# Expert blocks of 256 rows in a routed feed-forward kernel, with the up weights as the stationary operand

## The chip, the cores and the metric

The kernel runs on one core of a Trainium2 chip. The metric is the device time of one execution, in microseconds (us), lower is better. The core has a matrix engine (TensorE, PE in the profile; PEld are its weight loads), VectorE (DVE), ScalarE (ACT), GpSimd (POOL) and SyncE (SP, which here only issues transfers).

## The reference, cut to what matters

```python
# x: (128 graphs, 64 nodes, 256), so T = 8192 tokens of 256
x = x + gnn(layernorm(x), adj, W, a)          # graph attention, then elu
xf = layernorm(x).reshape(-1, 256)
logits = xf @ gate_w.T                        # 8 experts
topk_w, idx = top_k(logits, 2); topk_w = softmax(topk_w)
comb = zeros((8192, 8)).at[arange(8192)[:, None], idx].add(topk_w)
h  = silu(einsum('td,ehd->teh', xf, w1))      # w1: 8 x 512 x 256 (up)
eo = einsum('teh,edh->ted', h, w2)            # w2: 8 x 256 x 512 (down)
routed = einsum('te,ted->td', comb, eo)
shared = silu(xf @ sg_gate.T) * (xf @ sg_up.T) @ sg_down.T
out = x + routed + shared
```

All of it is float32. Only the two experts of each token have a weight, so 16,384 token rows go through one expert each.

## The kernel before, in words

The kernel has three stages with a barrier between them: `part_a`, `part_b`, `part_c`.

`part_a` walks over 16 groups of 512 tokens. It does the graph attention and both norms, chooses the experts, and GpSimd scatters each normed row into the region of its expert in device memory (`regions`, line 345). When all groups are done VectorE works out tables that say for each block of rows where it starts (`tile_row`), where its expert's weights start (`tile_exp`) and how many experts must have been split by then (`tile_num`, lines 744 to 781). SyncE pads each region's end with zero rows (line 290). Its last transfers also bring the raw weights of the first two experts into `w_raw` (line 285).

`part_b`, the expert stage, is the stage that changes. It runs over NB = 136 blocks of 128 rows, a fixed number (16,384 / 128, and one more for each expert). Every product of float32 values is made as three products in the format fp32r: a value is split into a high part (a copy to fp32r, written by ScalarE or GpSimd) and a low part (the value less the high part, by VectorE or GpSimd), and TensorE adds high x high, low x high and high x low. A matmul here loads a stationary operand of 128x128 and streams a moving operand past it. The weights of all eight experts, up and down, are split once, by GpSimd in the first 50 us of the stage (lines 878 to 890; the first expert by ScalarE and VectorE), and stay on chip as `w_hi` and `w_lo`.

All engines run the same software pipeline: `body(j, slot)` does the steps of several blocks at once, in an order written out by hand, four bodies unrolled in a loop. For TensorE, body j is:

- the up product of block j (line 996): 6 matmuls, the tokens (`xT_hi`, `xT_lo`, 128x128) stationary, 512 columns of weights moving;
- four transposes of the hidden values of block j-1 (line 1004), as the up product leaves tokens in the partitions and the down product wants hidden units there;
- two transposes of the rows of block j+1 (line 1011);
- the down product of block j-2 (line 1020): 12 matmuls of 256 moving columns.

ScalarE does the silu of block j (line 903), the high part of the transposed rows (907) and of the transposed hidden values (912). VectorE does the low parts (954, 958) and copies block j-2's result to `y_sb` (964). SyncE loads the rows of block j+3 (851) and stores the result of block j-2 after it has waited for the copy (863). Each of `rows` (4), `xT`, `hid`, `hT`, `ps_H`, `ps_HT`, `ps_Y` and `y_sb` (2 each) has several buffers. VectorE also makes eight small tables for the last stage during the last four bodies. An engine takes its instructions strictly in the order written, so one that waits holds up all that stand behind it on that engine.

`part_c` does the shared expert for each group of 512 tokens, gathers the two expert rows of each token from `expert_rows` and stores the output. It begins when all engines have left the expert stage.

Of the kernel before, what the change touches and what calls it, by code (L numbers as in the profile page):

```python
# [16 lines left out]
ALU = mybir.AluOpType  # L17
# [50 lines left out]
def gat_moe(nc, x, adj, W, a, gate_wT, experts, shared, out):  # L68
# [10 lines left out]
    REG = T + P  # L79
    NB = 2 * T // P + E  # L80
# [5 lines left out]
    y_dram = nc.dram_tensor("expert_rows", [NB * P, D], F32, kind="Internal").ap()  # L86

    with ExitStack() as top:
# [7 lines left out]
        w_raw = keep("w_raw", [P, 2, 2 * WC])  # L96
        w_first = (sem("w_first_even"), sem("w_first_odd"))
# [6 lines left out]
        tile_num = keep("tile_num", [P, NB], I32)  # L104
        row_of = keep("row_of", [P, NG, 2 * GT], U32)
# [12 lines left out]
def part_a(nc, top, sem, v):  # L118
    x, adj, W, a, gate_wT = v["x"], v["adj"], v["W"], v["a"], v["gate_wT"]
    T, D, N, E, KD, GT, TG, NG = (v[k] for k in ("T", "D", "N", "E", "KD", "GT", "TG", "NG"))  # L120
    REG, NB, WC = v["REG"], v["NB"], v["WC"]
    ST_L, ST_OH, ST_POS, ST = v["ST_L"], v["ST_OH"], v["ST_POS"], v["ST"]
    ident, stash_all, tile_row, tile_exp = v["ident"], v["stash_all"], v["tile_row"], v["tile_exp"]
    tile_num, row_of, weight_of = v["tile_num"], v["row_of"], v["weight_of"]
    w_raw, w_first, experts, offset = v["w_raw"], v["w_first"], v["experts"], v["offset"]
# [3 lines left out]
    with ExitStack() as ctx:  # L129
# [18 lines left out]
        jrow128 = sb("jrow128", [P, NB])  # L148
        zero_rows = sb("zero_rows", [P, D])
# [102 lines left out]
        def _(sp):  # L252
# [31 lines left out]
            for e in range(2):  # L284
                sp.dma_start(w_raw[:, e], experts[:, e]).then_inc(w_first[e], 16)

            sp.wait_ge(S["pad_ready"], 1)
            for e in range(E):
                first = sp.value_load(pad_row[0:1, e:e + 1], min_val=0, max_val=E * REG - P)
                sp.dma_start(regions[bass.ds(first, P), :], zero_rows[:]).then_inc(S["padded"], 16)  # L290
# [234 lines left out]
        def _(dve):  # L525
# [11 lines left out]
            ch.step(dve.tensor_scalar(jrow128[:], jrow[:], float(P), None, ALU.mult))  # L537
# [210 lines left out]
            do(dve.tensor_scalar(count_i[:], count[:], float(P - 1), None, ALU.add))  # L748
            do(dve.tensor_scalar(tiles_i[:], count_i[:], 7, None, ALU.logical_shift_right))
# [8 lines left out]
            do(dve.scalar_tensor_tensor(out=offset[:], in0=first_tile[:], scalar=-float(P), in1=exp_base[:], op0=ALU.mult, op1=ALU.add))  # L758
# [15 lines left out]
            do(dve.tensor_tensor(tab[:, 0], tab[:, 0], jrow128[:], ALU.add))  # L774
# [5 lines left out]
            do(dve.tensor_scalar(tile_exp[:], tab[:, 1], -1.0, float(2 * WC), ALU.add, ALU.mult))  # L780
# [3 lines left out]
def part_b(nc, top, sem, v):  # L784
    experts, E, D, KD, H, KH, WC, NB = (v[k] for k in ("experts", "E", "D", "KD", "H", "KH", "WC", "NB"))
    ident, tile_row, tile_exp, tile_num, regions, y_dram = (v[k] for k in ("ident", "tile_row", "tile_exp", "tile_num", "regions", "y_dram"))
    REG, NG, GT, stash_all, offset = (v[k] for k in ("REG", "NG", "GT", "stash_all", "offset"))
    ST_L, ST_OH, ST_POS, ST = (v[k] for k in ("ST_L", "ST_OH", "ST_POS", "ST"))
    w_raw, w_first, row_of, gap, gap_exp = (v[k] for k in ("w_raw", "w_first", "row_of", "gap", "gap_exp"))
    xT, xT_loaded, xT_dram, shared, s_loaded, y_stored = (v[k] for k in ("xT", "xT_loaded", "xT_dram", "shared", "s_loaded", "y_stored"))  # L790
    with ExitStack() as ctx:
# [3 lines left out]
        def psum(name, shape):  # L795
            return ctx.enter_context(nc.psum_tensor(name, shape, F32))

        w_hi = sb("w_hi", [P, E * 2 * WC], F32R)
        w_lo = sb("w_lo", [P, E * 2 * WC], F32R)
        rows = sb("rows", [P, 4, D])  # L800
        xT_hi = sb("xT_hi", [P, 2, KD, P], F32R)
        xT_lo = sb("xT_lo", [P, 2, KD, P], F32R)
        hid = sb("hid", [P, 2, H])
        hT_hi = sb("hT_hi", [P, 2, KH, P], F32R)
        hT_lo = sb("hT_lo", [P, 2, KH, P], F32R)
        y_sb = sb("y_sb", [P, 2, D])
# [3 lines left out]
        ps_X = psum("ps_X", [P, 512])  # L810
        ps_H = psum("ps_H", [P, 2, H])
        ps_HT = psum("ps_HT", [P, 2, KH, P])
        ps_Y = psum("ps_Y", [P, 2, 512])

        names = ("w_first_hi w_first_split w_split_hi w_split xT_ready xhi_ready xlo_ready h_ready silu_ready hT_ready "
                 "hhi_ready hlo_ready y_ready y_copied tables")
        S = {n: sem("b_" + n) for n in names.split()}
        S["w_loaded"] = [sem("b_w_loaded_even"), sem("b_w_loaded_odd")]
        S["rows_loaded"] = [sem(f"b_rows_loaded_{n}") for n in range(4)]
        S["y_stored"] = y_stored  # L820
        block = ctx.enter_context(nc.Block())

        EARLY = 6
        TABLE_STEPS = 8

        def steps(eng, body, by_weights=False):


            for j in range(-1, 4):
                body(j, j % 4, *([True] * by_weights))  # L830
            if by_weights:

                with eng.Fori(0, EARLY) as n:
                    for u in range(4):
                        body(n * 4 + (4 + u), u, True)
                eng.wait_ge(S["w_split"], E)
                with eng.Fori(EARLY, (NB - 8) // 4) as n:
                    for u in range(4):
                        body(n * 4 + (4 + u), u)
            else:  # L840
                with eng.Fori(0, (NB - 8) // 4) as n:
                    for u in range(4):
                        body(n * 4 + (4 + u), u)
            for j in range(NB - 4, NB + 2):
                body(j, j % 4)

        @block.sync
        def _(sp):
            def load(j, slot):
                r = sp.value_load(tile_row[0:1, bass.ds(j, 1)], min_val=0, max_val=E * REG - P)  # L850
                sp.dma_start(rows[:, slot], regions[bass.ds(r, P), :]).then_inc(S["rows_loaded"][slot], 64)

            def body(j, slot):
                par = slot % 2
                if inside(j + 3, NB) and (not isinstance(j, int) or j >= 0):

                    wait_if(sp, S["xT_ready"], j)
                    load(j + 3, (slot + 3) % 4)
                if inside(j - 2, NB):
                    sp.wait_ge(S["y_copied"], j - 1)  # L860
                    row = (j - 2) * P
                    dst = y_dram[row:row + P] if isinstance(j, int) else y_dram[bass.ds(row, P)]
                    sp.dma_start(dst, y_sb[:, par]).then_inc(S["y_stored"][par], 32)

            for j in range(3):
# [7 lines left out]
        def _(pool):  # L873
            pool.wait_ge(w_first[1], 16)


            pool.wait_ge(S["w_first_split"], 2)
            pool.dma_start(w_raw[:, 0], experts[:, 2]).then_inc(S["w_loaded"][0], 16)
            pool.sem_inc(S["w_split"], 1)
            for e in range(1, E):  # L880
                c = slice(e * 2 * WC, (e + 1) * 2 * WC)
                if e >= 2:
                    pool.wait_ge(S["w_loaded"][e % 2], 16 * (e // 2))
                pool.tensor_copy(w_hi[:, c], w_raw[:, e % 2]).then_inc(S["w_split_hi"], 1)
                pool.wait_ge(S["w_split_hi"], e)
                pool.tensor_tensor(w_lo[:, c], w_raw[:, e % 2], w_hi[:, c].bitcast(F32), ALU.subtract).then_inc(S["w_split"], 1)
                if e + 2 < E:

                    pool.wait_ge(S["w_split"], e + 1)
                    pool.dma_start(w_raw[:, e % 2], experts[:, e + 2]).then_inc(S["w_loaded"][e % 2], 16)  # L890

            pool.wait_ge(S["w_split"], E)
            pool.dma_start(w_raw[:].rearrange("p e c -> p (e c)")[:, 0:3 * WC], shared).then_inc(s_loaded, 16)
# [3 lines left out]
        def _(act):  # L897
            def body(j, slot):
                par = slot % 2
                if inside(j, NB):  # L900
                    act.wait_ge(S["h_ready"], j + 1)

                    act.activation(hid[:, par], ps_H[:, par], ACT.Silu).then_inc(S["silu_ready"], 1)  # L903
                if inside(j + 1, NB):
                    act.wait_ge(S["xT_ready"], j + 2)

                    act.copy(xT_hi[:, 1 - par].rearrange("p k t -> p (k t)"), ps_X[:, 0:D]).then_inc(S["xhi_ready"], 1)  # L907
                if inside(j - 1, NB):
                    act.wait_ge(S["hT_ready"], j)

                    wait_if(act, S["y_ready"], j - 2)
                    act.copy(hT_hi[:, 1 - par], ps_HT[:, 1 - par]).then_inc(S["hhi_ready"], 1)  # L912

            act.wait_ge(w_first[0], 16)
            for h in range(2):
                c = slice(h * WC, (h + 1) * WC)
                act.copy(w_hi[:, c], w_raw[:, 0, c]).then_inc(S["w_first_hi"], 1)
# [5 lines left out]
        def _(dve):  # L923
            def tables(n):

# [22 lines left out]

            def body(j, slot):
                par = slot % 2  # L950
                if inside(j + 1, NB):
                    dve.wait_ge(S["xhi_ready"], j + 2)
                    q = xT_hi[:, 1 - par].rearrange("p k t -> p (k t)")
                    dve.tensor_tensor(xT_lo[:, 1 - par].rearrange("p k t -> p (k t)"), ps_X[:, 0:D], q.bitcast(F32),  # L954
                                      ALU.subtract).then_inc(S["xlo_ready"], 1)
                if inside(j - 1, NB):
                    dve.wait_ge(S["hhi_ready"], j)
                    dve.tensor_tensor(hT_lo[:, 1 - par], ps_HT[:, 1 - par], hT_hi[:, 1 - par].bitcast(F32),  # L958
                                      ALU.subtract).then_inc(S["hlo_ready"], 1)
                if inside(j - 2, NB):  # L960
                    dve.wait_ge(S["y_ready"], j - 1)
# [365 lines left out]
```

## Time and profile before

| what | value |
|---|---|
| median of 3 runs (lowest, highest) | 1077.11 us (1074.91, 1077.15) |
| profiled execution: span from first to last instruction | 1072.7 us |
| PE busy, weight loads busy | 955.9 us (89%), 843.0 us (79%) |
| DVE, ACT, POOL busy | 612.2, 448.8, 382.7 us |
| bytes moved | 142.04 MB, 132 GB/s in the mean |

The page gives no time of its own for the profiled execution beside the span; the median of the runs lies 4.4 us above that span. Matmuls overlap in the records, so their mean duration is longer than the distance between two starts, and the distance is what counts. The 40 slices of the page are 26.8 us each: the first stage takes slices 1 to 11, the expert stage 12 to 30, the last stage the rest.

### The profile page before, as it was taken

To read this page: it belongs to the slowest core of one execution; us is meant where nothing else is said; L and a number is where in the kernel's file an instruction comes from. 1 tells how busy PE (TensorE), PEld (TensorE's weight loads), DVE (VectorE), ACT (ScalarE), POOL (GpSimd) and SP (SyncE) were. 2 spreads that over 40 slices of the span, in tenths; PEclk is the share of its full clock that TensorE was granted. 3 is DMA by queue.
4 is the path that set the end of the run, shared out by engine and by line. 5 is a ranking of instruction groups with operands and counts; after the bars stand their busy time and mean duration, and the time that the engine had idled before them with its cause. 6 is when DMAs were issued, how large, how long until landed. Compare 5 with 4: busy or idle time off the path is not lost. (4 is left out here: it accounts for less than half of the span.)

```text
span 1072.7 us, 21189 instructions
## 1 busy us (share of the span) xinstructions
PE 955.9 (89%) x5920; PEld 843.0 (79%) x5921; DVE 612.2 (57%) x1539; ACT 448.8 (42%) x882; POOL 382.7 (36%) x425
## 2 busy tenths in 40 slices
PE   4787777886339999999999999999989999999997
PEld 3576666774329889999999999999978888888887
DVE  3787777777434344444444444444476767767676
ACT  3665655663124344444444444444453333333331
POOL 3257777777669400000000000000005645545452
PEclk9988878887559999999999999999999999999999
DMA  5356657544655422222222222222224645546433
GB/s 147 114 182 231 199 180 235 197 150 172 236 199 187 171 73 74 76 77 74 78 73 78 73 76 76 76 76 73 78 77 137 190 144 156 162 135 187 149 111 118
DMA packets 109795, 142.04 MB, mean 132 GB/s; under 512 B 19136, under 2 KB 96192, under 8 KB 108608
## 3 DMA queue, kind: packets, MB, share of 16 engines
q1 hardware_dynamic: 96464, 100.17, 29.7%
q0 software_dynamic: 13296, 41.44, 11.0%
q8 instruction: 17, 0.28, 0.1%
q14 instruction: 18, 0.15, 0.1%
HBM read 80.75 MB, written 60.82 MB: 132 GB/s over the span
## 5 line engine op out<-in xcount | busy, mean ns | idle before, releaser
L1120 POOL DMA_INDIRECT y_in<-expert_rows,rows_l x128 | 133.8, 1045 | 561.8 <-issue 476.5
L954 DVE TENSOR_TENSOR xT_lo<-ps_X,xT_hi 128x256 fp32r<-128x256 f32 x136 | 57.8, 425 | 268.9 <-ACT xT_hi L907 268.9
L903 ACT ACTIVATE hid<-ps_H 128x512 f32<-128x512 f32 x136 | 81.3, 598 | 271.2 <-PE ps_H L996 271.2
L1020 PE MATMUL ps_Y<-w_hi,hT_hi 128*128 x544 | 164.4, 302 | 0.2 <-DVE hT_lo L958 0.2
L345 POOL DMA_INDIRECT regions<-xn,scatter_row x128 | 135.7, 1060 | 49.1 <-issue 48.8
L1020 PE MATMUL ps_Y<-w_hi,hT_lo 128*128 x544 | 153.0, 281 | 0.0
L1020 PE MATMUL ps_Y<-w_lo,hT_hi 128*128 x544 | 153.0, 281 | 0.0
L996 PE MATMUL ps_H<-w_hi,xT_hi 128*128 x272 | 109.5, 403 | 5.0 <-DVE xT_lo L954 3.4
L996 PE MATMUL ps_H<-w_hi,xT_lo 128*128 x272 | 108.4, 398 | 0.0
L996 PE MATMUL ps_H<-w_lo,xT_hi 128*128 x272 | 107.3, 395 | 0.0
L1020 PEld LDWEIGHTS ps_Y<-w_hi,hT_lo 128*128 128x128 f32 x544 | 103.4, 190 | 0.0
L1020 PEld LDWEIGHTS ps_Y<-w_hi,hT_hi 128*128 128x128 f32 x544 | 102.9, 189 | 0.4 <-issue 0.4
L1020 PEld LDWEIGHTS ps_Y<-w_lo,hT_hi 128*128 128x128 f32 x544 | 102.7, 189 | 0.0
L958 DVE TENSOR_TENSOR hT_lo<-ps_HT,hT_hi 128x512 fp32r<-128x512 f32 x136 | 94.1, 692 | 8.9 <-ACT hT_hi L912 0.7
L1004 PEld LDWEIGHTS ps_HT<-ident,hid 128*128 128x128 f32 x544 | 67.5, 140 | 18.4 <-issue 0.2
L1004 PE MATMUL ps_HT<-ident,hid 128*128 128x128 f32 x544 | 81.7, 273 | 0.0
L1156 ACT CAST hidT_h<-hidT 128x512 fp32r<-128x512 f32 x64 | 39.7, 620 | 99.4 <-DVE hidT L1224 99.4
L912 ACT CAST hT_hi<-ps_HT 128x512 fp32r<-128x512 f32 x136 | 80.5, 592 | 1.2 <-PE ps_HT L1004 1.2
L1264 PE MATMUL ps_D<-s_lo,hidT_h 128*128 128x256 f32 x256 | 72.4, 283 | 0.0
L1264 PE MATMUL ps_D<-s_hi,hidT_l 128*128 128x256 f32 x256 | 72.4, 283 | 0.0
L1264 PE MATMUL ps_D<-s_hi,hidT_h 128*128 128x256 f32 x256 | 72.3, 282 | 0.0
L1011 PE MATMUL ps_X<-ident,rows 128*128 128x128 f32 x272 | 52.7, 276 | 21.4 <-DMA rows<-regions 21.4
(170 smaller groups left out, 2087.3 us busy)
## 6 DMA issues: line engine op xcount, KB each, us to landing
rows<-regions SPq DMA_DIRECT2D x136, 128.0 KB
expert_rows<-y_sb SPq DMA_DIRECT2D x136, 128.0 KB
x_sb<-in_x SPq DMA_DIRECT2D x16, 512.0 KB
x_again<-in_x SPq DMA_DIRECT2D x16, 512.0 KB
x_rows<-x SPq DMA_DIRECT2D x16, 512.0 KB
xn_cols<-xn2T SPq DMA_DIRECT2D x16, 512.0 KB
xT<-xn_cols SPq DMA_DIRECT2D x16, 512.0 KB
x_in<-x_rows SPq DMA_DIRECT2D x16, 512.0 KB
```

The source lines that it names most:

```text
L345: pool.indirect_dma_start(out=regions, out_offset=bass.IndirectOffsetOnAxis(ap=scatter_row[:, par, c:c + 1], axis=0), in_=xn2[:, slot, c % ...
L903: act.activation(hid[:, par], ps_H[:, par], ACT.Silu).then_inc(S["silu_ready"], 1)
L912: act.copy(hT_hi[:, 1 - par], ps_HT[:, 1 - par]).then_inc(S["hhi_ready"], 1)
L954: dve.tensor_tensor(xT_lo[:, 1 - par].rearrange("p k t -> p (k t)"), ps_X[:, 0:D], q.bitcast(F32), ALU.subtract).then_inc(S["xlo_ready"], 1)
L958: dve.tensor_tensor(hT_lo[:, 1 - par], ps_HT[:, 1 - par], hT_hi[:, 1 - par].bitcast(F32), ALU.subtract).then_inc(S["hlo_ready"], 1)
L996: last = pe.matmul(ps_H[:, par], lhs[:, par, k], rhs[:, bass.ds(base + k * H, H)], start=(n == 0), stop=(n == 3 * KD - 1))
L1004: last = pe.transpose(ps_HT[:, 1 - par, k], hid[:, 1 - par, k * P:(k + 1) * P], ident[:])
L1011: last = pe.transpose(ps_X[:, k * P:(k + 1) * P], rows[:, nxt, k * P:(k + 1) * P], ident[:])
L1020: last = pe.matmul(ps_Y[:, par, 0:D], lhs[:, par, k], rhs[:, bass.ds(base2 + (WC + k * D), D)], start=(n == 0), stop=(n == 3 * KH - 1))
L1120: pool.indirect_dma_start(out=y_in[:, par, s, t], out_offset=None, in_=y_dram, in_offset=bass.IndirectOffsetOnAxis(ap=rows_l[:, par, c:c + ...
L1156: act.copy(hidT_h[:, par, b], hidT[:, b % 2]).then_inc(S["hhi_ready"], 1)
L1264: last = pe.matmul(ps_D[:, h, t], lhs[:, par, k, col], rhs[:, 2, k * D:(k + 1) * D], start=(n == 0), stop=(n == 3 * KH - 1))
```

## The change

The expert blocks have 256 rows (BT = 2 P), and there are NB = 71 of them (64, and 7 more). In the up product the weights are the stationary operand and 256 token columns move, so that the hidden values come out with hidden units in the partitions, and the transposes of the hidden values are gone together with `ps_HT`. The up product is 24 matmuls for each block of 256, and the down product is 24. Only the down weights are split once by GpSimd and kept on chip (`w_hi`, `w_lo`, half the size). The up weights are not kept: for each block SyncE loads the raw up weights of the block's expert (128x1024, 512 KB) into `up_raw` (two buffers), ScalarE writes `up_hi` and VectorE `up_lo`. The down product of a block now comes one body after its up product, and not two. `hid` has one buffer, `ps_X`, `ps_H` and `ps_Y` hold one block each.

The core of the diff (lines of the new kernel that take the place of those described above):

```diff
+    BT = 2 * P
+    REG = T + BT
+    NB = 2 * T // BT + E - 1
-            for e in range(2):
-                sp.dma_start(w_raw[:, e], experts[:, e]).then_inc(w_first[e], 16)
+            for e in range(4):
+                sp.dma_start(w_raw[:, e], experts[:, e, WC:2 * WC]).then_inc(w2_loaded[e], 16)
...
 SyncE, expert stage
+            def load_up(j, par):
+                wait_if(sp, S["uplo_ready"], j - 1)
+                hold(sp, S["held"])
+                base = sp.value_load(tile_up[0:1, bass.ds(j, 1)], min_val=0, max_val=(E - 1) * 2 * WC)
+                sp.dma_start(up_raw[:, par], by_expert[:, bass.ds(base, WC)]).then_inc(S["up_loaded"][par], 32)
             def body(j, slot):
                 par = slot % 2
+                if inside(j + 2, NB) and (not isinstance(j, int) or j >= 0):
+                    load_up(j + 2, par)
                 if inside(j + 3, NB) and (not isinstance(j, int) or j >= 0):
                     wait_if(sp, S["xT_ready"], j)
                     load(j + 3, (slot + 3) % 4)
+                if inside(j - 1, NB):
+                    sp.wait_ge(S["y_copied"], j * BP)
+                    row = (j - 1) * BT
+                    sp.dma_start(dst.rearrange("(t p) d -> p t d", p=P), y_sb[:, 1 - par]).then_inc(S["y_stored"][1 - par], 32)
+            load(0, 0)
+            load_up(0, 0)
+            load_up(1, 1)
+            for j in range(1, 3):
                 load(j, j)
...
 ScalarE, expert stage
+            def split_up(j, par):
+                act.wait_ge(S["up_loaded"][par], through(j, par, 16))
+                wait_if(act, S["h_ready"], (j - 1) * 2)
+                act.copy(up_hi[:, par], up_raw[:, par]).then_inc(S["uphi_ready"], 1)
+            body(j): silu(j, 0); split_hidden(j, 0); silu(j, 1);
+                     xT_hi of block j + 1; split_hidden(j, 1); split_up(j + 2)
...
 VectorE, expert stage
+            def split_up(j, par):
+                dve.wait_ge(S["uphi_ready"], j + 1)
+                dve.tensor_tensor(up_lo[:, par], up_raw[:, par], up_hi[:, par].bitcast(F32), ALU.subtract).then_inc(S["uplo_ready"], 1)
+            body(j): split_hidden(j, 0); xT_lo of block j + 1; split_hidden(j, 1);
+                     split_up(j + 2); then
                 if inside(j - 1, NB):
+                    wait_if(dve, S["y_stored"][1 - par], through(j - 3, 1 - par, 16))
+                    for t in range(BP):
+                        dve.wait_ge(S["y_ready"], (j - 1) * BP + (t + 1))
+                        dve.tensor_copy(y_sb[:, 1 - par, t], ps_Y[:, t, 0:D]).then_inc(S["y_copied"], 1)
...
 TensorE, expert stage, body(j)
+                    pe.wait_ge(S["xlo_ready"], j + 1)
+                    pe.wait_ge(S["uplo_ready"], j + 1)
+                    for b in range(KH):
+                        if b % 2 == 0:
+                            wait_if(pe, S["silu_ready"], (j - 1) * 2 + (b // 2 + 1))
+                        for k in range(KD):
+                            for lhs, rhs in ((up_hi, xT_hi), (up_hi, xT_lo), (up_lo, xT_hi)):
+                                last = pe.matmul(ps_H[:, b], lhs[:, par, col], rhs[:, par, k], ...)
-                    for k in range(KH):
-                        last = pe.transpose(ps_HT[:, 1 - par, k], hid[:, 1 - par, k * P:(k + 1) * P], ident[:])
+                    (4 transposes of the rows of block j + 1)
+                if inside(j - 1, NB):
+                    pe.wait_ge(S["hlo_ready"], j * 2)
+                    for t in range(BP):
+                        wait_if(pe, S["y_copied"], (j - 2) * BP + (t + 1))
+                        (12 matmuls of the down product of block j - 1, into ps_Y[:, t])
```

In `part_a` a new table `tile_up` says where a block's up weights start, the tables have 71 columns in place of 136, and eight pads of 256 zero rows take the place of eight of 128. GpSimd begins to split down weights at once, one expert of 128x1024 after the other, four buffers deep. The loop's counts and the tables' place in the last bodies follow the smaller NB.

## Rows read from the trace of the kernel before

**Rows 1.** The page: busy time by engine, then PE and its clock in 40 slices.

```profile
PE 955.9 (89%) x5920; PEld 843.0 (79%) x5921; DVE 612.2 (57%) x1539; ACT 448.8 (42%) x882; POOL 382.7 (36%) x425
...
PE   4787777886339999999999999999989999999997
...
PEclk9988878887559999999999999999999999999999
```

**Rows 2.** Timeline of PE, one block: start us, duration us, engine, line, operation.

```profile
599.97 0.36 PE L1020 MATMUL ps_Y<-w_hi,hT_hi 128*128 x1
...
601.47 0.40 PE L996 MATMUL ps_H<-w_hi,xT_hi 128*128 x1
...
602.87 0.60 PE L1004 MATMUL ps_HT<-ident,hid 128*128 128x128 f32 x4
...
603.30 0.38 PE L1011 MATMUL ps_X<-ident,rows 128*128 128x128 f32 x2
...
603.44 0.36 PE L1020 MATMUL ps_Y<-w_hi,hT_hi 128*128 x1
```

**Rows 3.** Timeline, same block: VectorE's last split and copy, SyncE's queue.

```profile
601.14 0.69 DVE L958 TENSOR_TENSOR hT_lo<-ps_HT,hT_hi 128x512 fp32r<-128x512 f32 x1
...
601.75 0.41 DVE L964 COPY y_sb<-ps_Y 128x256 f32<-128x256 f32 x1
...
602.34 0.39 SPq L863 DMA_DIRECT2D expert_rows<-y_sb  x1
...
603.99 0.39 SPq L851 DMA_DIRECT2D rows<-regions  x1
```

**Rows 4.** Timeline of SyncE's queue, two other blocks.

```profile
342.52 0.39 SPq L863 DMA_DIRECT2D expert_rows<-y_sb  x1
...
344.43 0.39 SPq L851 DMA_DIRECT2D rows<-regions  x1
...
349.70 0.39 SPq L863 DMA_DIRECT2D expert_rows<-y_sb  x1
...
351.17 0.39 SPq L851 DMA_DIRECT2D rows<-regions  x1
```

**Rows 5.** Timeline: last output store; then the line that waits for it (start us).

```profile
1069.25 0.39 SPq L1097 DMA_DIRECT2D out_rows<-out_sb  x1
...
L1107 SPq EVENT_SEMAPHORE  x1: 17/17/17, 1072.2 to 1072.2; - x1
```

**Rows 6.** Timeline, first row load and its reader; last, DMA issues by line.

```profile
307.02 0.43 SPq L851 DMA_DIRECT2D rows<-regions  x1
...
309.09 0.29 PEld L1011 LDWEIGHTS ps_X<-ident,rows 128*128 128x128 f32 x2 [21.52 <-DMA rows<-regions]
...
w_raw<-in_experts POOLq DMA_DIRECT2D x6, 1024.0 KB, 5.4
```

**Rows 7.** Timeline: a 128x1024 split on ScalarE and on VectorE, third stage.

```profile
794.47 1.04 ACT L1132 CAST s_hi<-w_raw 128x1024 fp32r<-128x1024 f32 x1 [2.69 <-PEq L791]
...
795.55 1.22 DVE L1166 TENSOR_TENSOR s_lo<-w_raw,s_hi 128x1024 fp32r<-128x1024 f32 x1 [1.97 <-ACT s_hi L1132]
```

**Rows 8.** Timeline: start of the expert stage; first and last copy to y_sb.

```profile
310.89 0.79 PE L996 MATMUL ps_H<-w_hi,xT_hi 128*128 x1 [1.10 <-DVE xT_lo L954]
...
311.48 0.63 PE L996 MATMUL ps_H<-w_hi,xT_lo 128*128 x1
...
311.90 0.63 PE L996 MATMUL ps_H<-w_lo,xT_hi 128*128 x1
...
324.55 0.42 DVE L964 COPY y_sb<-ps_Y 128x256 f32<-128x256 f32 x1
...
793.16 0.43 DVE L964 COPY y_sb<-ps_Y 128x256 f32<-128x256 f32 x1 [1.68 <-DMA expert_rows<-y_sb]
```

**Rows 9.** Windows of the first stage: length, busy us by engine (count), clock, DMA.

```profile
150.00:155.00 5.00, 4.20 (x15) 3.44 (x14) 4.42 (x20) 1.56 (x3) 4.22 (x5) 0.50 0.90 305
...
245.00:250.00 5.00, 2.58 (x18) 2.16 (x18) 4.71 (x16) 2.00 (x4) 4.00 (x7) 1.00 0.58 192
```

More of the change, by code:

```diff
@@ L93, in keep @@
             return top.enter_context(nc.sbuf_tensor(name, shape, dt))
-        w_raw = keep("w_raw", [P, 2, 2 * WC])
-        w_first = (sem("w_first_even"), sem("w_first_odd"))
+        w_raw = keep("w_raw", [P, 4, WC])
+        w2_loaded = [sem(f"w2_loaded_{n}") for n in range(4)]
         ident = keep("ident", [P, P])
@@ L836, in steps @@
                 eng.wait_ge(S["w_split"], E)
-                with eng.Fori(EARLY, (NB - 8) // 4) as n:
+                with eng.Fori(EARLY, LOOPS) as n:
                     for u in range(4):
@@ L840, in steps @@
             else:
-                with eng.Fori(0, (NB - 8) // 4) as n:
+                with eng.Fori(0, LOOPS) as n:
                     for u in range(4):
                         body(n * 4 + (4 + u), u)
-            for j in range(NB - 4, NB + 2):
+            for j in range(4 + 4 * LOOPS, NB + 1):
                 body(j, j % 4)
@@ L858, in body @@
                     load(j + 3, (slot + 3) % 4)
[L859 to L865, printed above, removed]
+                if inside(j - 1, NB):
+                    sp.wait_ge(S["y_copied"], j * BP)
+                    row = (j - 1) * BT
+                    dst = y_dram[row:row + BT] if isinstance(j, int) else y_dram[bass.ds(row, BT)]
+                    sp.dma_start(dst.rearrange("(t p) d -> p t d", p=P), y_sb[:, 1 - par]).then_inc(S["y_stored"][1 - par], 32)
[3 more added lines that the diff above has]
+            for j in range(1, 3):
                 load(j, j)
@@ L900, in body @@
                 if inside(j, NB):
-                    act.wait_ge(S["h_ready"], j + 1)
-                    act.activation(hid[:, par], ps_H[:, par], ACT.Silu).then_inc(S["silu_ready"], 1)
+                    silu(j, par, 0)
+                    split_hidden(j, par, 0)
+                if inside(j + 1, NB) and (isinstance(j, int) and j < 0):
+                    split_up(j + 1, 1 - par)
+                if inside(j, NB):
+                    silu(j, par, 1)
                 if inside(j + 1, NB):
                     act.wait_ge(S["xT_ready"], j + 2)
[L907 to L917, printed above, removed]
+                    wait_if(act, S["h_ready"], j * 2)
+                    act.copy(xT_hi[:, 1 - par], ps_X[:]).then_inc(S["xhi_ready"], 1)
+                if inside(j, NB):
+                    split_hidden(j, par, 1)
+                if inside(j + 2, NB):
+                    split_up(j + 2, par)
             steps(act, body)
@@ L960, in body @@
-                if inside(j - 2, NB):
-                    dve.wait_ge(S["y_ready"], j - 1)
-                    wait_if(dve, S["y_stored"][par], through(j - 4, par, 16))
-                    dve.tensor_copy(y_sb[:, par], ps_Y[:, par, 0:D]).then_inc(S["y_copied"], 1)
-                if isinstance(j, int) and NB - 4 <= j < NB:
-                    for n in range(2):
-                        tables((j - NB + 4) * 2 + n)
-            for h in range(2):
-                dve.wait_ge(S["w_first_hi"], h + 1)
-                c = slice(h * WC, (h + 1) * WC)
-                dve.tensor_tensor(w_lo[:, c], w_raw[:, 0, c], w_hi[:, c].bitcast(F32), ALU.subtract).then_inc(S["w_first_split"], 1)
+                    wait_if(dve, S["y_stored"][1 - par], through(j - 3, 1 - par, 16))
```

189 lines of the change are left out of this document (102 added, 87 removed).

## The prediction

> **What bounds the kernel now.** I read the page first. PE is busy 89% of the span, its clock is at full speed from slice 13 on, and in slices 14 to 29 (the expert stage) its busy digit is 9 throughout [rows 1]. A busy digit can hide waits, so I read the timeline of one block there. Two bodies start 3.47 us apart (599.97 and 603.44). In between TensorE goes from one piece to the next without a pause: 12 down matmuls 1.50 us, 6 up matmuls 1.40, the four hidden transposes 0.43, the two row transposes 0.14 [rows 2]. The stage is bound by TensorE. From the first copy to `y_sb` to the last (end 324.97 and 793.59) are 468.6 us, which is 135 bodies of 3.47 [rows 8]. The other two stages are not touched but for small tables.
>
> **What TensorE would need after the change.** Per block of 256 rows it now spends 2 x 3.47 = 6.94 us. The eight hidden transposes go, 2 x 0.43 = 0.86. The down product stays 24 matmuls, 2 x 1.50 = 3.00. The up product moves as many columns as before (24 x 256 in place of 12 x 512): 2.80 if it goes by columns as now, 3.00 if each of its matmuls takes what a down matmul of the same shape takes (1.50 / 12 = 0.125) [rows 2]. Four row transposes, 0.43. Sum 6.2 to 6.4, I take 6.2. With 71 blocks that is 440 us in place of 472. So if TensorE still sets the pace, the change gains about 35 us.
>
> **What the other engines must do.** VectorE: three splits of 128x512 at 0.69, one of 128x1024 at 1.22, two copies at 0.42: 4.1 us per block. ScalarE: five passes of 128x512, none of which I put above VectorE's 0.69, and 1.04: below 4.5 us [rows 3, 7, 8]. Neither is a bound by its load. The pads, the tables and the smaller down splits lie beside the scatters or run on a GpSimd queue that is ahead of need, so I cost them at nothing; if GpSimd were late it would be once, by a few us.
>
> **The wait that the change adds.** The order of the queues makes a ring. Follow one block:
> 1. VectorE's body j ends with the copies of y of block j-1.
> 2. SyncE's body j ends with a wait for both of these copies, then issues the store of y(j-1). All of body j+1 stands behind that wait, and its first step is the load of the up weights of block j+3.
> 3. ScalarE's body j+1 ends with the high part of these weights, for which the load must have landed.
> 4. VectorE's body j+1 does the low part, and only behind it, in program order, the copies of y(j), which don't need these weights at all.
> 5. These copies are what SyncE's body j+1 ends with.
>
> So from the copies of y(j-1) to the copies of y(j) runs a chain through one whole transfer, and it is closed on itself once per block. Two buffers of `up_raw` don't open it: the buffer that load(j+3) wants was free long before, and it is the SyncE queue that holds the load back. TensorE is tied to the ring by its wait for `y_copied` ahead of each half of the down product; the splits are ready before it asks for them.
>
> The length of the ring, step by step:
> - end of copy to issue of the store: 602.16 to 602.34, 0.18 [rows 3].
> - issue of that store to issue of the next load: 602.34 to 603.99, 1.65 (the loop's registers, a table value loaded, the issue) [rows 3]. It was 1.47 and 1.91 in other blocks [rows 4]. I take 1.65, as `load_up` has the same make as the row load.
> - issue to landing of 512 KB. No load of this size has a waiting reader before. The last output store, 512 KB with nothing beside it, took 1072.2 - 1069.25 = 2.95 us [rows 5]. From below: 128 KB to its reader took 309.09 - 307.02 = 2.07; from above: 1024 KB by GpSimd 5.4 [rows 6]. The middle of these two by size, 2.07 + 3/7 x 3.3 = 3.5. I take 2.95, the same size on the same queue; 3.5 stands as what company may make of it, since the 256 KB store is issued just ahead and a 256 KB row load behind.
> - ScalarE's high part 1.04, and the hand-over to VectorE 795.55 - 795.51 = 0.04 [rows 7]; 0.05 for seeing the landing, an estimate after that.
> - VectorE's low part 1.22 [rows 7]; its next instruction begins 0.08 before the end (601.14 + 0.69 against 601.75) [rows 3], so two copies of 0.42 behind it add 0.34 + 0.34 + 0.08 = 0.76. Together 1.9 with rounding against me.
>
> Sum: 0.18 + 1.65 + 2.95 + 0.05 + 1.04 + 0.04 + 1.9 = 7.8 us, more than TensorE's 6.2. TensorE would be idle some 1.6 us per block, in one piece between its row transposes and its down product, and the gain on TensorE is worth nothing. Bounds: with 1.47 and a transfer half way from 2.07 to 2.95, 2.5, it is 7.2; with 1.91 and 3.5 it is 8.6, which I widen to 8.8, as no row shows a store, an up load and a row load at once. The far ends of the transfer, 2.07 and 5.4, give 6.9 and 10.3.
>
> In sentences of its own: the Trainium skill, "DMA: Bandwidth & Descriptors", section "Anatomy of one DMA", puts a transfer issued by GpSimd at about 2.0 us fixed and the bytes at 436 GB/s. By that, 512 KB take an estimated 3.2 us. The rows have 2.95 for the store; no load of that size is seen to land. By the rule the ring is 8.05 us and the time some 17 us above my forecast.
>
> **The ends of the stage.** At the start the up weights must be fetched and split first. SyncE issues the load one step (an estimated 1.4 us, a little under the loop's 1.65) behind the first row load at 307.02: landing 308.4 + 2.95 = 311.4, high part 312.4, low part 313.7, then the low part of the rows, 314.4. Before, the up product began at 310.89 [rows 6 to 8], so 3.5 us later. The first up product runs at the lower clock as before (two starts 311.48 and 311.90, 0.42 apart) [rows 8] and is twice as long, but its block holds twice the rows. I put the first copy of y at 329, 4 us after 324.97. The ring then has 67 turns, since the last load of up weights is that of block 70 and the copy behind it is y(67). Then three down products and one up product follow at TensorE's pace, 3 x 3.0 + 2.8 = 11.8, and the copy: 12.
>
> Stage end: 329 + 67 x 7.8 + 12 = 863.6. Before: 793.6. That is 70 us more. The last stage starts as before when all queues are empty and is 278 us long in either. Profiled span 1072.7 + 70 = 1142.7; the runs' median lies 4.4 above the span, as now: **1147 us**.
>
> **Rivals.**
> *TensorE keeps the pace.* If the ring is not closed, by a transfer much shorter than any row shows or because the wait for the copies doesn't hold the next load as I read it, each block takes 6.2. Then 329 + 67 x 6.2 + 12 = 756.4, 37 us less than 793.6, and the time is 1040. It decides where issue to landing is under 7.8 - 6.2 = 1.6 less than I take, that is 1.35 us. Against it: even 128 KB took 2.07 [rows 6]. For it: only that I may have misread an order of four queues.
>
> *The clock falls.* TensorE would be idle once in each block. In the first stage the clock stood at 0.50 in a window with PE busy 4.20 of 5 us and at 1.00 in one with only 2.58 of 5 [rows 9], so idle time of this size can be borne but I can't tell where it ends. At the lower clock 512 columns take 0.42 [rows 8], and a block with 48 matmuls of 256 columns and its transposes 48 x 0.21 + 4 x 0.21 = 10.9 us, longer than the ring. Such a block leaves no idle time, so the clock would rise again and the two kinds take turns: (7.8 + 10.9) / 2 = 9.35, 67 x 1.55 = 104 us more, 1250. The Trainium skill, "TensorE: Matmul & The Clock Gate", section "HAM oscillation", tells of a loop that waits for a transfer between bursts of matmuls and falls to the low clock in each turn; the rule speaks against this change, and the 1.6 us per 7.8 here are a smaller part than in its example.
>
> *Some other link of the ring is shorter or longer.* 7.2 gives 1147 - 67 x 0.6 = 1107, 8.8 gives 1214. One between 6.3 and 7.2 would give 1047 to 1107; it breaks even at 7.8 - 70/67 = 6.75. The far end 10.3 gives 1314.
>
> **How the numbers follow.** The ring as forecast, 7.2 to 8.8 per block, 0.74; a ring shorter than that but over TensorE's pace, 0.06, of which 0.03 still slower, 0.01 level and 0.02 faster; TensorE keeps the pace, 0.10; the clock falls or the ring is longer than 8.8, 0.10. The predicted time is the first's, 1147. The range 1100 to 1214 holds the first and a little of the second, and leaves 0.2 out. A measurement of this kernel can't tell less than 0.2%, 2 us, from no change. Faster 0.12, same 0.01, slower 0.87.
>
> **What the new profile would show.** If I am right: PE at 7 or 8 tenths in the expert stage, and its down product (the first matmul of each block) waits for VectorE's copy to `y_sb`; ScalarE waits for the transfer of the up weights in every block; SyncE's queue waits for `y_sb` and issues the up load 1.5 to 1.9 us behind each store; two copies of one block lie 7.8 us behind those of the last. The hidden transposes are gone, and 24 up matmuls stand 0.12 us apart. I am wrong if PE is at 9 in all slices, if the up load is issued well ahead of the copies of the body before, or if the clock row shows less than 9 in the stage.

## The result, and the profile after

The changed kernel takes 1204.28 us (median of 4 runs, 1202.6 to 1209.58), the kernel before 1076.01 in the same set. The ratio is 1.1212, with a 95% interval of 1.1179 to 1.1245: 12% slower, 128 us. The forecast was 1147 in a range of 1100 to 1214. Direction and cause came out as forecast; the size was 57 us short, and the time lies 10 us inside the far end of the range.

The page of the changed kernel, in the same parts as [rows 1] (first line, PE and clock in 40 slices of 30.0 us):

```profile
PE 985.0 (82%) x6348; PEld 900.7 (75%) x6349; DVE 682.0 (57%) x1556; ACT 508.8 (42%) x898; POOL 366.5 (31%) x425
...
PE   4778877762488888788888888888877999999998
...
PEclk9888888865688988998889888988998999999999
```

The expert stage (it begins in slice 11; slices 12 to 31 are full) is no longer at 9 but at 7 and 8, and the clock has 8s among its 9s. The costliest groups of the page say who waits (busy us, mean ns, then idle time of the engine before them and what ended it):

```profile
L989 DVE TENSOR_TENSOR up_lo<-up_raw,up_hi 128x1024 fp32r<-128x1024 f32 x71 | 93.8, 1320 | 340.8 <-ACT up_hi L916 340.8
...
L1063 PE MATMUL ps_Y<-w_hi,hT_hi 128*128 x568 | 189.7, 334 | 95.4 <-DVE y_sb L1010 95.4
...
L916 ACT CAST up_hi<-up_raw 128x1024 fp32r<-128x1024 f32 x71 | 74.4, 1048 | 360.0 <-DMA up_raw<-in_experts 328.6
```

TensorE waits at the first down matmul for the copy to `y_sb`, VectorE for ScalarE's half of the up split, and ScalarE for the transfer. One turn of the ring in the timelines of SyncE's queue, ScalarE, VectorE and TensorE, put in order of time; they answer to [rows 2, 3]:

```profile
600.65 0.43 SPq L881 DMA_DIRECT2D expert_rows<-y_sb  x1
602.42 0.41 SPq L867 DMA_DIRECT2D up_raw<-in_experts  x1
603.86 0.43 SPq L860 DMA_DIRECT2D rows<-regions  x1
606.02 1.05 ACT L916 CAST up_hi<-up_raw 128x1024 fp32r<-128x1024 f32 x1 [4.84 <-DMA up_raw<-in_experts]
607.10 1.23 DVE L989 TENSOR_TENSOR up_lo<-up_raw,up_hi 128x1024 fp32r<-128x1024 f32 x1 [4.84 <-ACT up_hi L916]
608.24 0.75 DVE L1010 COPY y_sb<-ps_Y 128x256 f32<-128x256 f32 x2
608.90 0.38 PE L1063 MATMUL ps_Y<-w_hi,hT_hi 128*128 x1 [2.08 <-DVE y_sb L1010]
609.16 0.43 SPq L881 DMA_DIRECT2D expert_rows<-y_sb  x1
```

The reader sees the five steps of the ring one behind the other: store, 1.77 us to the issue of the up load, 3.60 until ScalarE starts, the two halves of the split, the two copies, and 0.17 later the next store. No link overlaps another by more than 0.1 us. Over 65 such blocks of the stage the issue of the up load lies 1.87 us behind the store in the mean, and ScalarE's start 3.51 behind that.

The tile `y_sb` shows how many turns at what length:

```profile
L1010 DVE COPY y_sb<-ps_Y x142: 409/415/425, 333.3 to 920.3; 128x256 f32<-128x256 f32 x142
```

The first block's copies end at 334.03, those of block 67 at 907.70, the last at 920.70. That is 67 turns of 8.56 us and a tail of 13.0.

### The profile page after: what moved, and what is told of

The parts are those of the page before. It is cut to its first block and busy times, and to the rows that moved or that the text cites. A ratio compares the mean times of both kernels' runs of the same rounds, so it can differ in the third digit from the quotient of the medians.

```text
span 1200.8 us, 20977 instructions
## 1 busy us (share of the span) xinstructions
PE 985.0 (82%) x6348; PEld 900.7 (75%) x6349; DVE 682.0 (57%) x1556; ACT 508.8 (42%) x898; POOL 366.5 (31%) x425
## 5 line engine op out<-in xcount | busy, mean ns | idle before, releaser
L989 DVE TENSOR_TENSOR up_lo<-up_raw,up_hi 128x1024 fp32r<-128x1024 f32 x71 | 93.8, 1320 | 340.8 <-ACT up_hi L916 340.8
L916 ACT CAST up_hi<-up_raw 128x1024 fp32r<-128x1024 f32 x71 | 74.4, 1048 | 360.0 <-DMA up_raw<-in_experts 328.6
L1040 PE MATMUL ps_H<-xT_hi,up_hi 128*128 128x256 f32 x568 | 162.0, 285 | 7.8 <-DVE xT_lo L999 7.8
L1040 PE MATMUL ps_H<-xT_lo,up_hi 128*128 128x256 f32 x568 | 161.4, 284 | 0.0
L1040 PE MATMUL ps_H<-xT_hi,up_lo 128*128 128x256 f32 x568 | 161.4, 284 | 0.0
L1040 PEld LDWEIGHTS ps_H<-xT_hi,up_hi 128*128 128x128 f32 x568 | 110.0, 194 | 8.9 <-DVE xT_lo L999 8.9
L1040 PEld LDWEIGHTS ps_H<-xT_lo,up_hi 128*128 128x128 f32 x568 | 109.7, 193 | 0.0
L1040 PEld LDWEIGHTS ps_H<-xT_hi,up_lo 128*128 128x128 f32 x568 | 109.6, 193 | 0.0
L984 DVE TENSOR_TENSOR hT_lo<-hid,hT_hi 128x512 fp32r<-128x512 f32 x142 | 101.8, 717 | 2.1 <-ACT hT_hi L930 2.1
L930 ACT CAST hT_hi<-hid 128x512 fp32r<-128x512 f32 x142 | 88.8, 626 | 2.3
```

The costliest lines, as they stand in the source:

```text
L916: act.copy(up_hi[:, par], up_raw[:, par]).then_inc(S["uphi_ready"], 1)
L930: act.copy(hT_hi[:, par, ks], hid[:, ks]).then_inc(S["hhi_ready"], 1)
L984: dve.tensor_tensor(hT_lo[:, par, ks], hid[:, ks], hT_hi[:, par, ks].bitcast(F32), ALU.subtract).then_inc(S["hlo_ready"], 1)
L989: dve.tensor_tensor(up_lo[:, par], up_raw[:, par], up_hi[:, par].bitcast(F32), ALU.subtract).then_inc(S["uplo_ready"], 1)
L1040: last = pe.matmul(ps_H[:, b], lhs[:, par, col], rhs[:, par, k], start=(n == 0), stop=(n == 3 * KD - 1))
```

## The experiments

**Theory.** The ring of the prediction sets the pace: copies of y, SyncE's queue, the transfer, the two halves of the split, the next copies. **Rivals.** The added bytes hold the stage, or TensorE's lower clock costs the time by itself.

### The ring cut in SyncE's queue

```diff
 def body(j, slot):   # SyncE
-    if inside(j + 2, NB) and ...: load_up(j + 2, par)
     if inside(j + 3, NB) and ...: load(j + 3, (slot + 3) % 4)
+    if inside(j + 3, NB) and ...: load_up(j + 3, 1 - par)
     if inside(j - 1, NB):
         sp.wait_ge(S["y_copied"], j * BP)
...                  # and ahead of the loop
+load_up(2, 0)
```

> SyncE issues the up load of block j+3 in body j, ahead of its wait for the copies to y_sb, in place of one body later behind it. The same bytes, the same splits. Theory (the ring through SyncE's queue sets the pace, 67 turns of 8.56 us): the transfer now starts a body earlier, the ring spans two bodies and no longer binds, the stage runs at TensorE's pace of 6.2 us per block: 67 x (8.56 - 6.2) = 158 us less than 1204, about 1046, and the clock row back at 9. Rival 1 (the doubled traffic of the stage, 148 against 132 GB/s in the mean, holds the transfers): the time stays near 1204, ScalarE still waits for the up weights. Rival 2 (TensorE's lower clock, 0.91 in the stage, costs the time by itself): a gain of less than half of this, above 1120.

Measured: 1046.91 us against 1074.88, ratio 0.9743 (0.9717 to 0.9769). PE and clock of its page, slices of 26.1 us, then the window 420 to 700 (busy us of PE, PEld, DVE, ACT, POOL with counts, granted clock, DMA share, GB/s):

```profile
PE   4788877787508999999999999999979999999997
...
PEclk9987898876558999999999999999989999999999
```

```profile
420.00:700.00 280.00, 280.00 (x2353) 280.00 (x2353) 175.29 (x272) 169.73 (x271) 0.00 (x0) 1.00 0.53 169
```

TensorE is busy in all 280 us, at full clock. A block takes 6.19 us. The same window has 75 GB/s in the kernel before, 123 in the changed kernel and 169 here: the stage carries the same added bytes in less time, so the traffic is no bound. (The expectation's 132 and 148 GB/s are means over the whole kernel.) This version beats both kernels.

### The ring cut at VectorE

```diff
 def body(j, slot):   # VectorE
-    if inside(j + 2, NB): split_up(j + 2, par)
     if inside(j - 1, NB): (the two copies to y_sb)
+    if inside(j + 2, NB): split_up(j + 2, par)
```

> Only VectorE's order in body j is changed: the two copies to y_sb stand ahead of the low part of the up weights of block j+2, not behind. The loads are issued at the same place of SyncE's queue as in the changed kernel. Theory: the ring is cut at its other end, as the copies no longer stand behind the landing of the next load; two blocks now share one trip through the transfer (about 8 us against 2 x 6.2), so TensorE sets the pace: about 1046. Rival 1 (traffic): near 1204. Rival 2 (it is the late issue alone, not the ring, that costs): near 1204, as the issue stays where it is.

Measured: 1047.13 us, ratio 0.9739 (0.9707 to 0.9771). SyncE issues the up load as late behind its store as in the changed kernel (1.87 us in the mean) and ScalarE starts as late behind that (3.51); a block takes 6.19. So neither late issue nor long transfer costs by itself. It is that they were in series with the copies, once per block:

```profile
600.96 0.42 DVE L1008 COPY y_sb<-ps_Y 128x256 f32<-128x256 f32 x1
...
601.89 0.42 DVE L1008 COPY y_sb<-ps_Y 128x256 f32<-128x256 f32 x1 [0.51 <-PE ps_Y L1063]
...
601.99 1.05 ACT L916 CAST up_hi<-up_raw 128x1024 fp32r<-128x1024 f32 x1 [1.75 <-DMA up_raw<-in_experts]
```

In this timeline the second copy waits for TensorE, as it should when TensorE sets the pace, and ScalarE still waits 1.75 us for the transfer, to nobody's cost.

### Both cuts

> Both cuts of the ring at once: SyncE issues the up load of block j+3 ahead of its wait for the copies, and VectorE copies to y_sb ahead of the low part of the up weights. Theory: each cut alone already left the stage at TensorE's pace (6.19 us per block with PE busy in all of it and the clock at 1.00), so the second cut brings nothing: 1045 to 1049. If some wait on the ring was still left at the start or the end of the stage, it would be some us faster, 1040 to 1044.

Measured: 1045.91 us, ratio 0.9754 (0.9729 to 0.9779), not to be told from either cut alone. The ring is gone with one cut.

### A smaller load in the ring

```diff
+                n = WC if isinstance(j, int) and j < 2 else WC // 4
-                sp.dma_start(up_raw[:, par], by_expert[:, bass.ds(base, WC)])
+                sp.dma_start(up_raw[:, par, 0:n], by_expert[:, bass.ds(base, n)])
```

> The up loads of blocks 2 and on bring only 256 of the 1024 columns (128 KB in place of 512); the rest of up_raw keeps the weights of the first blocks, so most of the up product has other weights. All splits and matmuls stay. Theory: issue to ScalarE's start falls from 3.5 us to 2.1 to 2.6 (128 KB of rows took 2.07), each turn of the ring by 0.9 to 1.4 us, in all 60 to 94 us: 1110 to 1144, and still over TensorE's pace. Rival 1 (traffic holds the stage): three quarters of the added bytes gone should bring most of the loss back, below 1080. Rival 2 (the clock costs the time): little change, above 1180.

The buffers keep columns of older weights, so the output is not the function's. Measured: 1112.58 us, ratio 1.0356 (1.0315 to 1.0398), 92 us less than the changed kernel. In the timeline, issue to ScalarE's start:

```profile
604.19 0.41 SPq L868 DMA_DIRECT2D up_raw<-in_experts  x1
...
606.22 1.05 ACT L917 CAST up_hi<-up_raw 128x1024 fp32r<-128x1024 f32 x1 [3.26 <-DMA up_raw<-in_experts]
```

2.16 us in the mean in place of 3.51: 1.35 us off each turn, and 67 x 1.35 = 90. What leaves the transfer leaves the time, one for one.

### SyncE's own steps moved off the ring

```diff
 def body(j, slot):   # SyncE, cut; the row load stands ahead, load_up(2, 0) ahead of the loop
+    base = up_base(j + 3)                     # the table value, read ahead of the wait
     sp.wait_ge(S["y_copied"], j * BP)
+    hold(sp, S["held"])
+    load_up(j + 3, 1 - par, base)
     sp.dma_start(... y_sb ...)
```

> SyncE reads the table value for the up load of block j+3 ahead of its wait for the copies of y, and issues the load directly behind that wait, with the store of y behind the load. The load still waits for the copies, so the ring stays closed. Theory: from the end of the copies to the issue of the load are now some 0.2 to 0.4 us and not 0.19 + 1.87: each turn 8.56 - 1.8 = 6.8 us, a little over TensorE's 6.2, 67 x 1.8 = 120 us less: about 1084. Rival 1 (traffic) and rival 2 (clock): no such change, above 1180. If the transfer itself was slowed by the store issued ahead of it, it lands earlier too, and the time goes to 1046 to 1070.

Measured: 1113.87 us, ratio 1.0368 (1.0327 to 1.0409), 90 us less than the changed kernel and not 120. The load is issued 0.24 us behind the copies, as meant, but:

```profile
605.40 0.41 SPq L871 DMA_DIRECT2D up_raw<-in_experts  x1
606.03 0.43 SPq L892 DMA_DIRECT2D expert_rows<-y_sb  x1
...
609.30 1.05 ACT L928 CAST up_hi<-up_raw 128x1024 fp32r<-128x1024 f32 x1 [3.43 <-DMA up_raw<-in_experts]
```

Issue to ScalarE's start is 3.96 us in the mean and not 3.51, now that the 256 KB store is issued 0.63 us behind the load. The turn is 0.24 + 3.96 + 1.05 + 0.04 + 1.88 = 7.2, as the stores are apart. My expectation took the transfer as fixed or shorter, and the store behind it made it longer. That the store is the reason is argued from its place and not shown. The edit moved it from 1.9 us ahead of the load to 0.63 behind it, and it moved the row load too, from 1.44 us behind the up load to 2.32 behind it.

### What makes the transfer 3.51 us

Row loads thinned to 32 KB from block 7 on, so that little follows the up load; the rest of the buffers keeps old rows, and the output is not the function's:

```diff
+                n = D if isinstance(j, int) and j < 4 else D // 8
-                sp.dma_start(rows[:, slot], regions[bass.ds(r, BT), :]...)
+                sp.dma_start(rows[:, slot, :, 0:n], regions[bass.ds(r, BT), 0:n]...)
```

> The changed kernel, in which the row load of each block behind the up load brings only 32 of 256 columns from block 7 on (the rest of the buffers keeps old rows). From issue of the up load to ScalarE's start it took 3.51 us in the mean, 0.51 more than the 3.00 of my sum. Theory A (company: the row load behind shares the transfer engines): 3.0 to 3.2, 67 x 0.4 = 25 us less, about 1178. Theory B (512 KB from device memory take 3.5 by themselves, the output store of the same size being no measure for a load): 3.4 to 3.5, 1195 to 1204.

Measured: 1204.1 us, ratio 1.1226 (1.1181 to 1.1272); issue to start 3.51 in the mean. The other 224 KB of the row load, 1.44 us behind, cost the up load nothing.

The up weights of each expert in one piece in device memory (`ups`, a new input; `tile_up` then counts its rows):

```diff
-                sp.dma_start(up_raw[:, par], by_expert[:, bass.ds(base, WC)])
+                sp.dma_start(up_raw[:, par], ups[bass.ds(base, P), :])
```

> The changed kernel, in which the up weights are also an array of their own with each expert's 512 KB in one piece, and the up loads read from it; before, the 128 rows of 4 KB lie 64 KB apart. Nothing else moves. Theory C (the far rows slow the read): issue to ScalarE's start falls from 3.51 to 3.0 to 3.2, about 1178. Theory B (the load takes what it takes): 3.4 to 3.5, 1195 to 1204.

Measured: 1196.48 us, ratio 1.1155 (1.1109 to 1.1202); issue to start 3.38. The distance of the rows costs 0.13 us per load, 8 us in all; the times of the runs alone, with intervals that overlap those of the changed kernel, would not show it. Most of the other 3.38 goes with the size of the load: 128 KB took 2.16, 512 KB takes 3.38 to 3.51. The output store of 512 KB (2.95, [rows 5]) was too short a measure for a load.

One rival was left without a run: the 256 KB store issued 1.9 us ahead of each up load. The changed kernel's first up load has no store ahead of it (the first line holds two loads, of blocks 0 and 1):

```profile
307.88 1.82 SPq L867 DMA_DIRECT2D up_raw<-in_experts  x2
...
311.19 1.04 ACT L916 CAST up_hi<-up_raw 128x1024 fp32r<-128x1024 f32 x1 [30.51 <-DMA up_raw<-in_experts]
```

That is 3.31 us from issue to start, with another up load behind it. By this one load the store accounts for some 0.2 us, and not for the distance from 2.95. Heavier company does cost. One up load ran beside the shared expert's weights, 1536 KB that GpSimd fetches:

```profile
341.27 0.57 POOL L907 DMA_DIRECT2D w_raw<-in_shared  x1 [0.30 <-POOL w_lo L900]
...
344.21 0.40 SPq L867 DMA_DIRECT2D up_raw<-in_experts  x1
...
350.17 1.04 ACT L916 CAST up_hi<-up_raw 128x1024 fp32r<-128x1024 f32 x1 [6.69 <-DMA up_raw<-in_experts]
```

It took 5.96 us to its reader, with the transfer engines busy 96% between 344 and 350. This happens once.

### TensorE's idle time filled

```diff
+                    for n in range(12):
+                        pe.matmul(ps_F[:, 0:D], w_hi[:, 0:P], w_hi[:, 0:D], start=True, stop=True)
                     pe.wait_ge(S["hlo_ready"], j * 2)
```

> The changed kernel with 12 more matmuls in each body of TensorE, of down weights by themselves into a PSUM tile nobody reads, between the row transposes and the down product, where TensorE stood idle 0.4 to 2.1 us per block. The ring is as in the changed kernel. At 0.12 us each they take 1.4 us per block, 102 us over the stage, all of it in the idle time. Theory (the ring of 8.53 us per block hides what TensorE does, and the lower clock of 0.91 cost nothing): the clock row goes to 9 throughout and the time stays at 1204 within 5 us. Rival (the clock that fell costs some of the loss by itself, as it makes the down product late): with the clock at full speed the time falls by 10 us or more.

Measured: 1222.24 us, ratio 1.1388 (1.1363 to 1.1413), 18 us slower than the changed kernel. The window 420 to 900 has the clock at 1.00:

```profile
420.00:900.00 480.00, 434.42 (x3530) 423.54 (x3529) 203.08 (x331) 201.19 (x330) 0.00 (x0) 1.00 0.39 120
```

The full clock brought nothing back, so the rival that the lower clock costs the time falls. My own number (within 5 us) missed too. The store-to-load step is the same, 1.87, but issue to ScalarE's start is 3.68 us in place of 3.51, 11 us over 67 turns. In the two profiles another 3 us lie in the tail and 1 at the start, where TensorE's work is not hidden, and 3 in the first stage, which the edit leaves alone. Why the transfer was longer beside more matmuls stays open: in the changed kernel it was 3.52 us both in the 26 turns with low-clock matmuls and in the 32 without (from 410 us on). The ring cut at VectorE, with TensorE busy throughout, had 3.51 too.

### GpSimd's subtraction left out

This runs on the kernel with the cut in SyncE's queue.

```diff
-                pool.tensor_tensor(w_lo[:, c], w_raw[:, e % 4], w_hi[:, c].bitcast(F32), ALU.subtract)
+                pool.memset(w_lo[:, c].bitcast(F32), 0.0)
```

> The kernel with the up load issued ahead of the wait, in which GpSimd writes zeros in place of the low parts of the down weights (a memset in place of the subtraction with two inputs); the output lacks these parts. In the changed kernel VectorE's splits of 128x1024 took 2.4 to 3.4 us, in place of 1.22, while GpSimd ran that subtraction, in the first 30 us of the stage. Theory (the two engines can't both run such an instruction on operands on chip, and VectorE stands until GpSimd's ends): VectorE's splits take 1.22 to 1.4 from the first on, the first copy to y_sb comes 3 to 6 us earlier and the time is 3 to 8 us below 1047. Rival (VectorE was slowed by the transfers, which stay): no change, splits still of 2.4 us and more.

Measured: 1044.53 us, ratio 0.9738 (0.9712 to 0.9763), against 0.9743 of the kernel that it was made from; the time can't tell them apart. The tile `up_lo` can (min/median/max in ns), the changed kernel first:

```profile
L989 DVE TENSOR_TENSOR up_lo<-up_raw,up_hi x71: 1224/1225/3431, 312.3 to 905.8; 128x1024 fp32r<-128x1024 f32 x71
```

```profile
L990 DVE TENSOR_TENSOR up_lo<-up_raw,up_hi x71: 1224/1225/1227, 315.6 to 746.0; 128x1024 fp32r<-128x1024 f32 x71
```

Not one of the 71 splits is slow any more. The first split and the first copies, first in the kernel it was made from, then here:

```profile
312.14 2.30 DVE L990 TENSOR_TENSOR up_lo<-up_raw,up_hi 128x1024 fp32r<-128x1024 f32 x1 [15.51 <-ACT up_hi L917]
...
333.13 0.74 DVE L1011 COPY y_sb<-ps_Y 128x256 f32<-128x256 f32 x2
```

```profile
315.58 1.23 DVE L990 TENSOR_TENSOR up_lo<-up_raw,up_hi 128x1024 fp32r<-128x1024 f32 x1 [15.80 <-ACT up_hi L917]
...
333.39 0.74 DVE L1011 COPY y_sb<-ps_Y 128x256 f32<-128x256 f32 x2
```

From the one to the other are 21.0 us before and 17.8 here, so 3.2 less; the stage began 3.2 later in this profile, and the first copies come at the same time. The 3.2 are a net figure: GpSimd is done sooner with each expert, its own weight loads move forward, and the third up load took 9.45 us to its reader (318.13 to 327.58) in place of 7.53 (315.76 to 323.29). Of my two numbers the splits came out, and the time did not: I had 3 to 8 us less, and it is 2.4, within the intervals.

## Why the prediction was right, and where it was short

**What bounds, and the ring: right.** The steps of the ring stand in the trace in the order given, and each of its two ends, cut alone, brings the stage to TensorE's pace. Of the signs named ahead these were seen: TensorE waits for `y_sb`, ScalarE for the transfer, SyncE issues the up load 1.76 to 2.16 us behind each store (I had said 1.5 to 1.9). One sign of being wrong was seen as well, a clock row below 9; more on it below.

**TensorE's own need: right.** I had 6.2 us per block; the cut kernels take 6.19. The up matmuls stand 0.12 us apart, as the down matmuls do. The gain of "about 35 us" was loose: my own 472 less 440 is 32. The rival "TensorE keeps the pace" had 1040 for its time, and the kernels in which it does keep it take 1046 to 1047. So this is what the 256-row blocks and the missing transposes are worth: 28 us. The ring hid it and took 128 more.

**The terms that were mis-sized.** The stage ended at 920.7 and not at 863.6, 57 us later:

| term | forecast | measured | over the stage |
|---|---|---|---|
| issue of the up load to ScalarE's start | 3.00 | 3.51 | 67 x 0.51 = 34 us |
| store to issue of the up load | 1.65 | 1.87 | 67 x 0.22 = 15 us |
| rest of the ring | 3.15 | 3.18 | 2 us |
| first copies to `y_sb` end | 329 | 334.0 | 5 us |
| tail | 12 | 13.0 | 1 us |

The first is the term that was furthest off: I took a store for a load, where my own interpolation between two loads gave 3.5 and was set aside as "company". The row load behind was no company (experiment with thin rows), and the store ahead has some 0.2 us of it by the first load of the stage; the rest goes with the size of the load. The upper bound of the range had used 3.5 and 1.91, close to the 3.51 and 1.87 measured, so the range held for that reason and not by luck. The Trainium skill's fit ("DMA: Bandwidth & Descriptors", "Anatomy of one DMA"), which is for transfers issued by GpSimd, gave an estimated 3.2 us for 512 KB; measured were 3.51 until the reader started, above the fit and above my 2.95.

The second is SyncE's own step ahead of the new load: where a row load stood 1.65 behind the store, the up load stands 1.77 behind it in most bodies and over 2 in one of four, the one with the loop's branch.

The 2 us in the rest of the ring come mostly from the one load beside the shared expert's weights; over the turns behind it the rest is 3.15, as forecast. My working of VectorE's part had an error that cancelled: the two copies add 0.34 + 0.42 - 0.08 = 0.68 and not 0.76, and the 1.9 that I used is what the timeline has (607.10 to 608.99).

The first copies, 5 us late, hold an item that I had cost at nothing. GpSimd's queue was ahead of need, but it was in VectorE's way:

```profile
315.62 2.37 POOL L900 TENSOR_TENSOR w_lo<-w_raw,w_hi 128x1024 fp32r<-128x1024 f32 x1
```

```profile
315.73 3.35 DVE L989 TENSOR_TENSOR up_lo<-up_raw,up_hi 128x1024 fp32r<-128x1024 f32 x1 [0.49 <-ACT up_hi L916]
```

These two lines of the changed kernel begin 0.11 us apart. GpSimd ends at 317.99, and VectorE at 319.08, which is 1.09 later: all but 0.14 of its usual 1.23 came after GpSimd was done. GpSimd's cast, which has one input in SBUF, held it as well:

```profile
323.21 2.52 DVE L989 TENSOR_TENSOR up_lo<-up_raw,up_hi 128x1024 fp32r<-128x1024 f32 x1
...
323.60 1.05 POOL L898 CAST w_hi<-w_raw 128x1024 fp32r<-128x1024 f32 x1
```

The cast ends at 324.65 and the split 1.08 later. The other slow splits of the changed kernel also end 1.08 or 1.09 us after a GpSimd instruction. In the experiment without the subtraction the casts stayed, but none of them ran beside a split of the up weights. The kernel before had a GpSimd subtraction of twice the size beside a split whose source lies in PSUM, and that was not held:

```profile
312.97 4.55 POOL L886 TENSOR_TENSOR w_lo<-w_raw,w_hi 128x2048 fp32r<-128x2048 f32 x1
...
314.74 0.42 DVE L954 TENSOR_TENSOR xT_lo<-ps_X,xT_hi 128x256 fp32r<-128x256 f32 x1 [4.09 <-ACT xT_hi L907]
```

So the change had moved VectorE's splits of hidden values from PSUM to SBUF, the memory that GpSimd reads too, had added those of the up weights there, and made both sensitive to GpSimd. The Trainium skill ("SBUF — State Buffer", "Who interferes with whom") states that a VectorE instruction with two inputs in SBUF contends with a GpSimd instruction that reads SBUF, and not with one that only writes it. The trace agrees: up to 3.43 us in place of 1.22 beside the subtraction, 2.52 beside the cast, 1.22 beside the memset. It is not the whole delay. From the first row load to the end of the first copies I had 22.0 us, the changed kernel took 27.6, and without the subtraction it is 24.8; the other 2.8 were not traced.

**The clock rival: half right.** The clock did fall, to 0.91 in the stage, which I had named as a sign against me. It cost nothing that a run could show. In the turn shown above TensorE's down product went to the lower clock soon after it began:

```profile
609.24 0.28 PE L1063 MATMUL ps_Y<-w_lo,hT_hi 128*128 x1
...
609.53 0.42 PE L1063 MATMUL ps_Y<-w_hi,hT_lo 128*128 x1
609.75 0.41 PE L1063 MATMUL ps_Y<-w_lo,hT_hi 128*128 x1
...
613.00 0.28 PE L1063 MATMUL ps_Y<-w_hi,hT_hi 128*128 x1
```

The next stores were 8.35 us apart, no more than others. The slower matmuls only used up idle time of the ring (the wait ahead of the next down product was 0.41 us in place of 2.08). My price of 10.9 us for a block at the low clock assumed that a whole block runs so; in this turn the clock rose again within the down product.

## What to carry to other kernels

Write down, for each wait in an in-order queue, what stands behind it, and follow that until you come back to the wait: a closed chain with a transfer in it costs its full length every turn, however many buffers there are. Here one line moved ahead of a wait, in either of two queues, was worth 157 us and turned a kernel 12% slower than its parent into one 2.6% faster.

For the length of such a chain, price a load by loads and not by a store of the same size, and add the issuing engine's own steps, 1.9 of 8.5 us here.

## What the runs showed of the hardware

- A load issued by SyncE took 2.16 us until its reader began for 128 KB and 3.51 for 512 KB; with the rows in one piece 3.38; with a 256 KB store issued 0.63 us behind it 3.96 (argued to be the store); with a 256 KB row load 1.44 us behind it no more than with one of 32 KB; beside a 1536 KB load by GpSimd 5.96, once.
- VectorE with both operands in SBUF stands still while GpSimd's subtraction or cast from SBUF runs (1.22 us became up to 3.43 and 2.52); with one operand in PSUM it does not (0.42 beside a running subtraction, as alone). With a memset in place of the subtraction no split of the up weights was slow.
- From 420 to 900 us the granted clock was 0.91 in the changed kernel, where TensorE waited 0.4 to 2.6 us once in 8.5: no down product behind a wait of 1.2 us or less had low-clock matmuls, and nearly all behind one of 1.8 to 2.2 us did. It was 1.00 in the kernel with the idle time filled (longest wait 1.6) and, from 420 to 800, in those with turns of 7.2 us (longest 1.2).
